# Two of four groups' first layer norm applied on ScalarE, with the orders of all engines written anew

## The chip, the cores and the metric

The kernel runs on the 8 cores of one Trainium2 chip. Each core takes 8 of the 64 batch elements and no core talks to another. The metric is the device time of the slowest core in microseconds, a median over runs.

## The reference, cut to what matters

Every one of the 64 elements is a 128x128 tile: 128 tokens of 128 features. Four residual layers follow one another, each behind a layer norm without scale and offset.

```python
def layernorm(x, eps=1e-5):
    return (x - mean(x)) / sqrt(var(x) + eps)          # over the 128 features
def gnn0(x, adj):                                      # per element
    h = (1 + eps) * x + adj @ x
    return relu(h @ W1 + b1) @ W2 + b2                 # 128 -> 256 -> 128
def ffn0(x):                                           # 8 experts of 256, the 2 best of 8 gates are summed
    mask = one_hot(top_k(x @ Wg + bg, 2)).sum()
    return sum(mask[e] * (gelu(x @ W1[e] + b1[e]) @ W2[e] + b2[e]) for e in range(8))
# gnn1: normalised graph layers over 25 of the tokens, in 5 overlapping node groups
# ffn1: 8 experts of 128 with softmax weights of the 2 best, plus the normed input itself
x = x + gnn0(layernorm(x), adj)
x = x + ffn0(layernorm(x))
x = x + gnn1(layernorm(x), adj)
x = x + ffn1(layernorm(x))
```

## The kernel before

**Work.** A core holds its 8 elements as 4 groups of 2 tiles (`GROUPS`, `SIZE`). All arithmetic is fp32; products that need accuracy are split into a high and a low fp32r part, so one FFN chunk `z` is three matmuls (L866, L867, L870): high weights by high input, low weights by high input, high weights by low input. The main loop runs over `STEPS`: index 0 to 31 are the 8 experts of the first FFN for each of the 4 groups (two z chunks per expert), 32 to 47 the 8 experts of the second FFN for two packs of 3 tiles with the tokens outside the 25, 48 to 55 the same for the 2 tiles that collect the 25 core tokens. For step i TensorE makes the z chunks of step i and, two steps behind (`LAG`), the second products `y` (L892) of step i-2; ScalarE makes a GELU of each chunk (L426); VectorE adds `y` times the gate weight to the sum (`acc`, L591, one instruction per tile). z has 2 PSUM banks, y has 3, so z(i) waits for the GELU of two chunks before, and y(i) for the `acc` of step i-3.

**Orders.** There is one instruction stream per engine, written out by hand. Everything beside the main loop is a named step (`stats0`, `norm0`, `agg0`, `hid0`, `x1`, `xt0`, ...) that is called from a table per engine: `PE_PLACES`, `ACT_PLACES`, `DVE_PLACES`, `POOL_PLACES`. An entry ("norm0", 2, 1, 1) puts step norm0 of group 2 beside loop index 1, at its place 1 of 4; index -1 is ahead of the loop. Each engine works its stream in order, and semaphores tie the streams together. A step that waits holds back all that is behind it on its engine.

**The first layer, per group n.** `stats0` on VectorE takes mean and variance of the 2 tiles (L636, L639, L641), GpSimd raises the variance to -0.5 (`rstd`, L526), `norm0` on VectorE writes `normed0` as subtract and multiply, one instruction per tile (L647). `agg0` on TensorE multiplies by the adjacency (L909; groups 0 and 1 add (1+eps) x by a second product L912, groups 2 and 3 have it added into `adj` by VectorE's `eye`, L660). ScalarE copies to `agg0_t`; `hid0` (L919) and its ReLU (L439) follow, then the `x1` products (L935, L941; for group 0 the bias rows are the step `bias`, L930) and VectorE's residual add (L677, L680). For group 0 the two halves of hid0 are the steps `hid0` and `hid0_end`.

**Then** `stats1`, `norm1` (L636, L647) and `xt0`: TensorE transposes (L955), ScalarE copies `xt_hi`, VectorE subtracts to `xt_lo` (L687), and z can start. The expert weights are split in pieces: ScalarE copies `w_hi`, VectorE subtracts `w_lo` (`split`, L804). `score0` to `score2` (L967 and the chain of small VectorE instructions from L696 or L703) give the gate weights. Steps `warm` (L1060) multiply zeros into a spare bank so that TensorE is not idle; 46 of these matmuls stand ahead of loop index 2.

**The second graph layer** lies beside the second FFN: among others `conv` (TensorE L1039, VectorE L796, L799), `fuse` (TensorE L1047), `x3c` (VectorE L755), then `stats4`, `norm4`, `xt2`, `score2` for the last 8 steps.

## Time and profile before

| what | value |
|---|---|
| median of 3 runs | 122.13 us (121.71 to 123.09) |
| profiled execution, its own time | 121.25 us |
| its span, slowest core (core 5) | 119.5 us |
| spans of the 8 cores | 118.9 to 119.5 us |
| granted TensorE clock, mean | 1.00 |
| outside the span | 121.25 - 119.5 = 1.75 us |

All times in rows are microseconds from the span's start on the slowest core. Busy time of TensorE is modelled at its end, so neighbouring rows overlap by some 0.17 us; intervals between the starts of two rows are the better measure.

### The profile page before, as it was taken

What the parts mean: (1) busy time and instruction counts of PE and PEld (TensorE: products, weight loads), DVE (VectorE), ACT (ScalarE), POOL (GpSimd) and SP (SyncE); (2) the same over time, 40 slices, a digit from 0 to 9 for tenths busy, and PEclk for the clock granted to TensorE, in tenths of its full rate; (3) what the DMA queues carried; (4) which work ended last, traced back from release to release, by engine and by line L of the source; (5) the groups of instructions that cost most, each with busy time, mean ns of one, the idle gap of its engine ahead of it and who ended that gap; (6) DMA issues with size and microseconds to landing.
All of it is one profiled execution on the core that took longest, in us unless ns stands there. A gap on an engine that the chain in (4) does not pass through costs nothing.

```text
span 119.5 us, 2684 instructions; the slowest of 8 cores (118.9 to 119.5 us)
## 1 busy us (share of the span) xinstructions
PE 114.0 (95%) x905; PEld 108.5 (91%) x905; DVE 92.5 (77%) x383; ACT 59.5 (50%) x132; POOL 19.6 (16%) x32
## 2 busy tenths in 40 slices
PE   6699999999999999999999999999999999999990
PEld 4479899989999999999999999999899999989990
DVE  0568789587897884699487198869979879998992
ACT  3325478944663637447455674544360353144540
POOL 5222333004212010000053002000430200222000
PEclk9999999999999999999999999999999999999999
DMA  2798999950000000000000000000000000100101
GB/s 79 166 276 248 332 293 368 326 194 0 8 0 0 4 17 10 0 3 8 6 0 0 0 4 23 5 0 4 7 5 3 0 0 10 56 0 5 49 20 44
DMA packets 4953, 7.69 MB, mean 64 GB/s; under 512 B 596, under 2 KB 3052, under 8 KB 4812
## 3 DMA queue, kind: packets, MB, share of 16 engines
q1 hardware_dynamic: 4792, 7.42, 20.3%
q8 instruction: 7, 0.11, 0.4%
q10 hardware_dynamic: 148, 0.10, 0.3%
q14 instruction: 6, 0.05, 0.1%
HBM read 6.79 MB, written 0.52 MB: 61 GB/s over the span
## 4 chain that ended last, share of the span: by engine, by line
PE 87%; DVE 5%; DMA 3%; issue 1%; POOL 1%; DVEq 0%; POOLq 0%
PE y L892 34%; PE z L866 9%; PE z L870 9%; PE z L867 9%; DMA x_in<-in_x 3%; PE y L1060 2%; PE pa L1026 2%; DVE out_r L591 2%; PE pa L919 1%; PE pb L919 1%; PE pb L1017 1%; PE pa L1017 1%; PE pa L909 1%; PE pb L941 1%; PE pa L941 1%
## 5 line engine op out<-in xcount | busy, mean ns | idle before, releaser
L426 ACT ACTIVATE hid<-z,tiny 128x256 f32<-128x256 f32 (+1 forms) x88 | 43.0, 493 | 36.8 <-PE z L870 36.6
L892 PE MATMUL y<-stage,hid 128*128 128x128 f32 x384 | 57.6, 277 | 0.2
L892 PEld LDWEIGHTS y<-stage,hid 128*128 128x128 f32 x384 | 50.5, 191 | 1.3 <-issue 0.6
L866 PE MATMUL z<-xt_hi,w_hi 128*128 128x256 f32 (+1 forms) x88 | 33.0, 375 | 0.0
L870 PE MATMUL z<-xt_lo,w_hi 128*128 128x256 f32 (+1 forms) x88 | 25.7, 292 | 0.0
L867 PE MATMUL z<-xt_hi,w_lo 128*128 128x256 f32 (+1 forms) x88 | 25.7, 292 | 0.0
L591 DVE SCALAR_TENSOR_TENSOR x<-y,weights,x 128x128 f32<-128x128 f32 x58 | 17.6, 344 | 2.9 <-PE y L892 2.7
L526 POOL TENSOR_TENSOR rstd<-var_eps,pow_half 128x2 f32<-128x2 f32 (+2 forms) x13 | 10.6, 817 | 56.1 <-DVE var_eps L641 56.1
L866 PEld LDWEIGHTS z<-xt_hi,w_hi 128*128 128x128 f32 x88 | 16.9, 192 | 0.2
L867 PEld LDWEIGHTS z<-xt_hi,w_lo 128*128 128x128 f32 x88 | 16.9, 192 | 0.1
L870 PEld LDWEIGHTS z<-xt_lo,w_hi 128*128 128x128 f32 x88 | 16.6, 189 | 0.0
L591 DVE SCALAR_TENSOR_TENSOR out_r<-y,weights,out_r 128x128 f32<-128x128 f32 x48 | 13.8, 343 | 0.2
L1060 PE MATMUL y<-warm 128*128 128x256 bf16 x46 | 7.6, 315 | 1.1 <-DVE warm L836 1.1
L1060 PEld LDWEIGHTS y<-warm 128*128 128x128 bf16 x46 | 4.9, 113 | 2.3 <-DVE warm L836 1.1
L538 POOL TENSOR_TENSOR power<-pow_base,exponent 128x3 f32<-128x3 f32 (+1 forms) x3 | 2.4, 804 | 14.2 <-DVE exponent L709 14.2
L591 DVE SCALAR_TENSOR_TENSOR out_c<-y,weights,out_c 128x128 f32<-128x128 f32 x16 | 4.4, 344 | 0.2 <-PE y L892 0.2
L687 DVE TENSOR_TENSOR xt_lo<-pc,xt_hi 128x384 fp32r<-128x384 f32 (+1 forms) x3 | 1.5, 510 | 3.6 <-ACT xt_hi L417 3.6
L636 DVE BATCH_NORM_STATS2 stats<-x_in 128x6 f32<-128x128 f32 x8 | 1.9, 282 | 3.1 <-DMA x_in<-in_x 3.1
L804 DVE TENSOR_TENSOR w_lo<-stage,w_hi 128x512 fp32r<-128x512 f32 x6 | 4.1, 684 | 0.0
L417 ACT ACTIVATE w_hi<-stage 128x512 fp32r<-128x512 f32 x6 | 3.8, 626 | 0.0
L639 DVE BATCH_NORM_AGGREGATE mean_var<-stats 128x2 f32<-128x6 f32 x26 | 3.2, 165 | 0.4
L647 DVE TENSOR_SCALAR normed<-x_in,mean_var,rstd 128x128 f32<-128x128 f32 x8 | 2.4, 341 | 1.3 <-POOL rstd L526 1.3
(195 smaller groups left out, 145.8 us busy)
## 6 DMA issues: line engine op xcount, KB each, us to landing
stage<-in_e_w SPq DMA_DIRECT2D x12, 256.0 KB, 8.6
late_in<-in_late SPq DMA_DIRECT2D x1, 1408.0 KB, 13.1
x_in<-in_x SPq DMA_DIRECT2D x4, 128.0 KB, 4.7
adj<-in_adj SPq DMA_DIRECT2D x4, 128.0 KB, 5.0
b_diag<-in_b_diag SPq DMA_DIRECT2D x1, 384.0 KB, 9.4
out_rest<-out_r SPq DMA_DIRECT2D x2, 192.0 KB, 1.9
g_w<-in_g_w SPq DMA_DIRECT2D x2, 128.0 KB, 4.7
block<-in_block SPq DMA_DIRECT2D x1, 256.0 KB, 9.3
```

The costliest lines, as they stand in the source:

```text
L417: return nc.scalar.activation(dst, src, ACT.Copy)
L426: nc.scalar.activation(hid[:, q % HID_RING, 0:w], z[q % Z_RING][:, 0:w], ACT.Gelu, bias=bias)\
L526: nc.gpsimd.tensor_tensor(rstd[k][:, at], var_eps[k][:, at], pow_half[:, 0:at.stop - at.start], ALU.pow)\
L538: nc.gpsimd.tensor_tensor(power[k][:, at], pow_base[:, 0:at.stop - at.start], exponent[k][:, at], ALU.pow)\
L591: return V.scalar_tensor_tensor(out=to, in0=y_bank(i, part)[rows, j * P:(j + 1) * P], scalar=weights[kind][rows, n, 0, j, e:e + 1], in1=sr ...
L639: V.bn_aggr(mean_var[k][:, b, :], stats[k][:, b, :]).then_inc(ln[k]["moments"], 1)
L804: V.tensor_tensor(w_lo[:, at], stage[:, i, :], w_hi[:, at].bitcast(F32), ALU.subtract)\
L866: mm(dst, w_hi[:, cols], xt_hi[kind][:, span], start=True, stop=False)
L867: mm(dst, w_lo[:, cols], xt_hi[kind][:, span], start=False, stop=False)
L870: mm(dst, w_hi[:, cols], xt_lo[kind][:, span], start=False, stop=True).then_inc(s["z_ready"], 1)
L892: last = mm(y_bank(i, part)[:, j * P:(j + 1) * P], hid[:, q % HID_RING, j * P:(j + 1) * P], stage[:, piece, at:at + P], start=(c == 0), st ...
L1060: mm(y[1][:, 0:2 * P], warm[:, 0:P], warm[:, :], start=True, stop=True)
```

## The change

`norm0` of groups 1 and 2 (`BY_ACT`) is split between two engines: VectorE makes one small instruction per group, `shift = -mean * rstd` (128x2), and ScalarE writes the two `normed0` tiles as `Identity(rstd * x + shift)`. TensorE's agg0 of these groups waits for the new semaphore `act_normed`. Groups 0 and 3 are as before. All tables of places are written anew; the number of matmuls, the number of warm matmuls and the DMA queue are unchanged.

```diff
+BY_ACT = (1, 2)
+        shift = sb("shift", [P, B])
@@ ScalarE
+            def norm0(n):
+                act.wait_ge(s["shift_done"], BY_ACT.index(n) + 1)
+                for b in range(n * SIZE, (n + 1) * SIZE):
+                    nc.scalar.activation(normed[0][:, b, :], x_in[:, b, :], ACT.Identity, bias=shift[:, b:b + 1],
+                                         scale=rstd[0][:, b:b + 1]).then_inc(s["act_normed"], 1)
@@ VectorE, norm_apply(k, n)
                 dve.wait_ge(ln[k]["rstd"], n + 1)
+                if k == 0 and n in BY_ACT:
+                    V.scalar_tensor_tensor(out=shift[:, at], in0=mean_var[0][:, at, 0], scalar=-1.0, in1=rstd[0][:, at],
+                                           op0=ALU.mult, op1=ALU.mult).then_inc(s["shift_done"], 1)
+                    return
@@ TensorE, agg0(n)
-                    pe.wait_ge(ln[0]["normed"], b + 1)
+                    if n in BY_ACT:
+                        pe.wait_ge(s["act_normed"], BY_ACT.index(n) * SIZE + k + 1)
+                    else:
+                        pe.wait_ge(ln[0]["normed"], (n - sum(m < n for m in BY_ACT)) * SIZE + k + 1)
@@ the tables, two lines of each for the pattern
-    ("x1", 1, -1, 0), ("xt0", 0, -1, 0), ("warm", 13, -1, 0), ("agg0", 2, -1, 0), ("warm", 14, -1, 0),
+    ("xt0", 0, -1, 0), ("x1", 1, -1, 0), ("score0", 0, 0, 3), ("hid0", 2, 1, 2), ("rows0", 0, 3, 1),
```

**TensorE before group 1's agg0.** `pa`, `pb`, `pc`, `y0`, `y2` are PSUM banks. Before, from the bias rows on:

```order
L930 MATMUL y0<-b2_row,ones_r 128x128
L930 MATMUL y2<-b2_row,ones_r 128x128
L1060 MATMUL y1<-warm 128x256 x2
L919 MATMUL pa<-agg0_t,g0_w1 128x256
L919 MATMUL pb<-agg0_t,g0_w1 128x256
```

and now, from the end of group 0's agg0 to the first product of group 1's:

```order
L1077 MATMUL y1<-warm 128x256 x4
L936 MATMUL pa<-agg0_t,g0_w1 128x256
L1077 MATMUL y1<-warm 128x256 x2
L936 MATMUL pb<-agg0_t,g0_w1 128x256
L1077 MATMUL y1<-warm 128x256 x2
L947 MATMUL y0<-b2_row,ones_r 128x128
L947 MATMUL y2<-b2_row,ones_r 128x128
```

The bias rows (L930, now L947) went from ahead of group 0's hid0 products (L919, now L936) to behind them, and two pairs of warm matmuls now stand between hid0 and group 1's agg0.

**TensorE just ahead of the first z.** Before, from the warm matmuls behind group 1's hid0:

```order
L1060 MATMUL y1<-warm 128x256 x12
L935 MATMUL pc<-b2_row,ones_r 128x256
L941 MATMUL pc<-g0_w2,hid0_t 128x128 x4
L955 MATMUL pa<-tiny,normed1 128x128 x2
L1060 MATMUL y1<-warm 128x256 x2
L909 MATMUL pb<-adj,normed0 128x128 x2
L1060 MATMUL y1<-warm 128x256 x4
```

and now, from the warm matmuls ahead of it:

```order
L1077 MATMUL y1<-warm 128x256 x6
L936 MATMUL pc<-agg0_t,g0_w1 128x256 x2
L1077 MATMUL y1<-warm 128x256 x2
L926 MATMUL pb<-adj,normed0 128x128 x2
L1077 MATMUL y1<-warm 128x256 x4
L972 MATMUL pa<-tiny,normed1 128x128 x2
L952 MATMUL pc<-b2_row,ones_r 128x256
L958 MATMUL pc<-g0_w2,hid0_t 128x128 x4
```

Group 1's x1 (L935 and L941, now L952 and L958) went from ahead of group 0's transposes (L955, now L972) to behind them, agg0 of group 2 to ahead of them, and no warm matmul stands any longer between the transposes and z.

**ScalarE in the same stretch.** Before, from group 0's first ReLU:

```order
L439 ACTIVATE hid0_t<-pa,tiny 128x256
L439 ACTIVATE hid0_t<-pb,tiny 128x256
L417 ACTIVATE agg0_t<-pc 128x256
L417 ACTIVATE w_hi<-stage 128x512
L439 ACTIVATE hid0_t<-pc,tiny 128x256 x2
```

and now:

```order
L449 ACTIVATE hid0_t<-pa,tiny 128x256
L442 ACTIVATE normed0<-x_in,shift,rstd0 128x128 x2
L449 ACTIVATE hid0_t<-pb,tiny 128x256
L421 ACTIVATE agg0_t<-pc 128x256
L442 ACTIVATE normed0<-x_in,shift,rstd0 128x128 x2
L421 ACTIVATE w_hi<-stage 128x512
```

The two new applications of a pair each (L442) stand between the two ReLUs (L439, now L449) of group 0, and between group 1's `agg0_t` and the first weight split.

**VectorE around conv and x3c** (loop index 41 to 45; `out_r` rows are acc, y0, y1, y2 its banks). Before:

```order
L591 SCALAR_TENSOR_TENSOR out_r<-y0,weights1,out_r 128x128
L796 TENSOR_TENSOR conv<-pa,late_in 128x512
L799 TENSOR_SCALAR conv<-conv 128x512
L591 SCALAR_TENSOR_TENSOR out_r<-y0,weights1,out_r 128x128 x2
L591 SCALAR_TENSOR_TENSOR out_r<-y1,weights1,out_r 128x128 x3
L755 TENSOR_TENSOR x3c<-pb,x2c 128x256
L636 BN_STATS stats4<-x3c 128x6 x2
L639 BN_AGGR mean_var4<-stats4 128x2 x2
L641 TENSOR_SCALAR var_eps4<-mean_var4 128x2
L591 SCALAR_TENSOR_TENSOR out_r<-y2,weights1,out_r 128x128 x3
L591 SCALAR_TENSOR_TENSOR out_r<-y0,weights1,out_r 128x128
L647 TENSOR_SCALAR normed4<-x3c,mean_var4,rstd4 128x128 x2
```

and now:

```order
L810 TENSOR_TENSOR conv<-pa,late_in 128x512
L813 TENSOR_SCALAR conv<-conv 128x512
L601 SCALAR_TENSOR_TENSOR out_r<-y0,weights1,out_r 128x128 x3
L601 SCALAR_TENSOR_TENSOR out_r<-y1,weights1,out_r 128x128 x3
L769 TENSOR_TENSOR x3c<-pb,x2c 128x256
L646 BN_STATS stats4<-x3c 128x6 x2
L649 BN_AGGR mean_var4<-stats4 128x2 x2
L651 TENSOR_SCALAR var_eps4<-mean_var4 128x2
L601 SCALAR_TENSOR_TENSOR out_r<-y2,weights1,out_r 128x128 x3
L661 TENSOR_SCALAR normed4<-x3c,mean_var4,rstd4 128x128 x2
```

One acc tile that stood ahead of conv (L796, now L810) is now behind it, so six and not five stand between conv and x3c (L755, now L769), and norm4 (L647, now L661) has three and not four ahead of it.

## Rows read from the trace of the kernel before

**Rows 1.** Page, part 1: busy us of each engine, share of the span, instructions.
```profile
PE 114.0 (95%) x905; PEld 108.5 (91%) x905; DVE 92.5 (77%) x383; ACT 59.5 (50%) x132; POOL 19.6 (16%) x32
```

**Rows 2.** Waits of TensorE over the span: total us, times, longest.
```profile
PE pb L967 <- DVE xt_lo L687: 0.3, 1, 0.3
```

**Rows 3.** Timeline of TensorE, start of the program: start us, us, engine, line, operation.
```profile
8.04 0.60 PE L919 MATMUL pa<-agg_t,g_w 128*128 128x256 f32 x2
...
9.07 0.46 PE L909 MATMUL pc<-adj,normed 128*128 128x128 f32 x2
...
10.03 1.06 PE L941 MATMUL y<-g_w,hid_t 128*128 128x128 f32 x8
...
11.79 1.47 PE L1060 MATMUL y<-warm 128*128 128x256 bf16 x12
13.19 0.38 PE L935 MATMUL pc<-b_row,ones_r 2*128 2x256 f32 x1
...
14.50 0.38 PE L955 MATMUL pa<-tiny,normed 128*128 128x128 f32 x2
...
15.74 0.36 PE L866 MATMUL z<-xt_hi,w_hi 128*128 128x256 f32 x1
...
19.07 0.61 PE L892 MATMUL y<-stage,hid 128*128 128x128 f32 x4
```

**Rows 4.** Timeline of ScalarE, same stretch.
```profile
7.34 0.38 ACT L417 ACTIVATE agg_t<-pa 128x256 f32<-128x256 f32 x1 [2.71 <-PE pa L912]
...
14.92 0.38 ACT L417 ACTIVATE xt_hi<-pa 128x256 fp32r<-128x256 f32 x1 [1.57 <-PE pa L955]
```

**Rows 5.** ScalarE groups by shape, 0 to 19 us: busy us, mean ns, idle before.
```profile
L417 ACT ACTIVATE w_hi<-stage 128x512 fp32r<-128x512 f32 x3 | 1.9, 627 | 0.0
...
L439 ACT ACTIVATE hid_t<-pa,tiny 128x256 f32<-128x256 f32 x1 | 0.5, 473 | 1.0 <-PE pa L919 1.0
```

**Rows 6.** Timeline of VectorE, start of the program.
```profile
10.68 0.29 DVE L677 TENSOR_TENSOR x<-y,x_in 128x128 f32<-128x128 f32 x1 [0.23 <-PE y L941]
...
12.20 0.69 DVE L804 TENSOR_TENSOR w_lo<-stage,w_hi 128x512 fp32r<-128x512 f32 x1
13.48 0.60 DVE L647 TENSOR_SCALAR normed<-x,mean_var,rstd 128x128 f32<-128x128 f32 x2 [0.59 <-POOL rstd L526]
```

**Rows 7.** Timeline of GpSimd, start of the program.
```profile
7.84 0.70 POOL L526 TENSOR_TENSOR rstd<-var_eps,pow_half 128x2 f32<-128x2 f32 x1 [2.20 <-DVE var_eps L641]
...
12.38 1.07 POOL L526 TENSOR_TENSOR rstd<-var_eps,pow_half 128x2 f32<-128x2 f32 x1 [1.15 <-DVE var_eps L641]
```

**Rows 8.** Chain that ended last, 85 to 86.5 us.
```profile
84.91 0.34 PE y L892 x3
...
85.78 0.05 issue
85.83 0.68 PE y L892 x4
```

**Rows 9.** Chain that ended last, around TensorE's conv product.
```profile
97.84 0.89 PE pa L1039 x8
```

**Rows 10.** Timeline of VectorE, 97 to 110 us.
```profile
98.92 0.68 DVE L796 TENSOR_TENSOR conv<-pa,late_in 128x512 f32<-128x512 f32 x1
...
99.97 1.38 DVE L591 SCALAR_TENSOR_TENSOR out_r<-y,weights,out_r 128x128 f32<-128x128 f32 x5
101.38 0.42 DVE L755 TENSOR_TENSOR x3c<-pb,x2c 128x256 f32<-128x256 f32 x1
...
102.72 1.13 DVE L591 SCALAR_TENSOR_TENSOR out_r<-y,weights,out_r 128x128 f32<-128x128 f32 x4
103.77 0.60 DVE L647 TENSOR_SCALAR normed<-x3c,mean_var,rstd 128x128 f32<-128x128 f32 x2
...
106.72 0.19 DVE L703 TENSOR_REDUCE score<-pb 128x16 f32<-128x32 f32 x1
```

**Rows 11.** Timeline of GpSimd, same stretch.
```profile
102.89 0.70 POOL L526 TENSOR_TENSOR rstd<-var_eps,pow_half 128x2 f32<-128x2 f32 x1 [8.59 <-DVE var_eps L641]
```

More of the change, by code:

```diff
@@ L324, in program @@
             agg1_ps agg1_done hid1_ps hid1_b_done hid1_done supp_t_ps supp_t_done supp_ps supp_done
-            conv_ps conv_b_done conv_done fuse_ps x3c_done stored""".split()
+            shift_done act_normed conv_ps conv_b_done conv_done fuse_ps x3c_done stored""".split()
         s = {n: sem(n) for n in names}
@@ L492, in split @@
                 copy(w_hi[:, i * PIECE:(i + 1) * PIECE], stage[:, i, :]).then_inc(s["w_hi_done"], 1)
-            steps = {"agg0": agg0, "hid0": hid0, "hid0_end": lambda n: hid0_half(n, 1),
+            steps = {"norm0": norm0, "agg0": agg0, "hid0": hid0, "hid0_end": lambda n: hid0_half(n, 1),
                      "xt0": lambda n: xt(0, n), "xt1": lambda n: xt(1, n), "xt2": lambda n: xt(2, n),
```

16 lines of the change are left out of this document (9 added, 7 removed), and 59 rows, old and new, of tables (ACT_PLACES, DVE_PLACES, PE_PLACES, POOL_PLACES).

## The prediction

> **What bounds the kernel now.** I read the busy times first: TensorE is busy for 95% of the span, VectorE for 77% [rows 1]. Then TensorE's waits: after the first matmuls it waits once in the middle of the program, 0.3 us for `xt_lo` of the last stage [rows 2]. So from the first `z` to about 100 us the end is set by the sum of matmuls, which the change leaves as it is. What can move are three places. One is the start, up to the first `y` at 19.07 [rows 3], where TensorE works in a chain with the others and fills its gaps with warm matmuls. One is around 85.8 us, where `y` comes late [rows 8]. The last is the stretch behind `x3c` at 101.38, where VectorE works with hardly a gap until the last gate scores at 106.72 [rows 10]. I read the start as a timeline of each engine, and the other two as a chain and as VectorE's timeline.
>
> **The change, part by part. The start.** In the kernel before, group 0's hid0 products begin at 8.04, group 1's agg0 at 9.07, group 0's x1 products at 10.03, and group 1's hid0 ends where the 12 warm matmuls begin, at 11.79 [rows 3].
>
> Now hid0 has no bias rows ahead of it. It waits only for `agg0_t`, done at 7.34 + 0.38 = 7.72 [rows 4], so it starts at 7.77. Behind it come its two halves (0.44 each, half of the 128-row pair's price before), four warm matmuls and the bias rows. Twelve warm matmuls take 13.19 - 11.79 = 1.40, or 0.117 each, so four are 0.47; the bias rows I price like the 0.38 of L935 [rows 3], rounded to 0.36. Agg0 of group 1 starts at 7.77 + 0.88 + 0.47 + 0.36 = 9.48, which is 0.41 later than the 9.07 of before.
>
> Is its operand there? `rstd` of group 1 ends at 7.84 + 0.70 = 8.54 [rows 7]. The new `shift` is one small VectorE instruction, about 0.19 like the small reduction at 106.72 [rows 10], so ScalarE may start at 8.78, just as its first ReLU (8.26 + 0.47) ends. No row shows `Identity` on 128x128 with two operand columns. The copy of 128x512 takes 0.63 [rows 5] and that of 128x256 0.38 [rows 4], so 128 columns less are 0.12 and a 128x128 copy is 0.26. The ReLU with a bias column takes 0.47 against 0.38, so one column adds 0.09. The scale column adds between 0 and 0.09 again. The bounds of one tile are 0.35 and, if size saves nothing, 0.63 + 0.18 = 0.81; I take 0.44, since the step in the rows from 512 to 256 columns is a clear one. The two tiles are ready at 9.22 and 9.66. TensorE wants them at 9.48 and, two products on, at 9.93. So ScalarE's new work is covered with 0.27 to spare: the cover is TensorE's own hid0, warm matmuls and bias rows.
>
> A rule of the Trainium skill speaks against this move: "ScalarE: Activation LUTs", section "Rules for kernel authors", says to give additions and multiplications to VectorE, and its section "What ACT_TABLE_LOAD costs" gives an ACTIVATE 186 ns + 0.833 ns per element plus 93 ns per operand column, an estimate of 0.48 here. The rows agree with 93 ns for the bias column (0.09). By that rule the two tiles would lose about 0.2 against VectorE's 0.60 for two, and the time would be 122.3; by the rows it is hidden.
>
> The x1 products of group 0 then start at 10.03 + 0.41 = 10.44. VectorE's add at 10.68 and norm1 at 13.48 [rows 6] hang on them and move to 11.09 and 13.89. Group 2's `shift` stands ahead of that add: VectorE no longer spends 0.60 on normed tiles and begins group 2's statistics at 8.76. They take about 1.0, as just one such set stands between the adds (two from 10.68) and `w_lo` at 12.20 [rows 6]. So `rstd` starts near 9.75 and takes 0.70 to 1.07 [rows 7], and `shift` ends at 10.64 to 11.04, ahead of 11.09.
>
> The 1.07 is the instruction that ran beside VectorE's `w_lo` subtraction at 12.20 [rows 6, 7]; the new `rstd` of group 2 runs beside `eye`, which also reads two tensors from SBUF. The Trainium skill says the same in "GPSIMD Engine Reference", section "Key points": GpSimd shares its SBUF interfaces with VectorE instructions that have two SBUF inputs. By the rule the 1.07 holds and `shift` is ready 0.05 before the add; without it 0.45 before. The sum is the same only because x1 is later.
>
> Norm1's second tile ends at 13.89 + 0.60 = 14.49. TensorE has by then done x1 and hid0 (11.79 - 10.03 = 1.76, to 12.20), eight warm matmuls (0.94), agg0 of group 2 (0.45) and four warm ones (0.47): 14.06. So it waits some 0.3 for norm1 and ends the transposes at 14.65. Only then comes x1 of group 1, 14.50 - 13.19 = 1.31 [rows 3], and the first `z` starts at 15.96 against 15.74. Meanwhile `xt_hi` (0.38) and, behind the statistics of group 3, `xt_lo` get ready. From first `z` to first `y` it was 19.07 - 15.74 = 3.33 with two warm matmuls (0.23) in it; they are gone, so 3.10. First `y`: 15.96 + 3.10 = 19.06 against 19.07. **Start: 0.0.** The gap of the warm matmuls was closed, but the chain of group 0 grew by the same amount. Bounds: -0.4, if group 1's agg0 is not late, and +0.4, from ScalarE at 0.81 per tile: 8.78 + 1.62 - 9.93 = 0.47.
>
> **The loop.** VectorE is rid of 0.60 per group in the start, but TensorE is the bound there, so this buys nothing by itself. Around 85.8 the chain shows 0.05 of issue, and four passes of `y` that took 0.68, where three took 0.34, so four should take 0.45 [rows 8]: 0.28 lost, as the acc before was late. In the new order the low rows of the gate weights (about 0.3) stand earlier, in a gap of VectorE, and the acc comes 0.3 earlier. I take **-0.2** (bounds 0 and -0.28).
>
> **Around conv.** TensorE's product ends at 97.84 + 0.89 = 98.73 [rows 9], VectorE began conv at 98.92 behind an acc tile. Now the tile stands behind. Conv can start at 98.78 - 0.2 = 98.58. It takes 99.97 - 98.92 = 1.05; six acc tiles follow at 1.38 / 5 = 0.276 each, 1.66, not five: x3c at 98.58 + 1.05 + 1.66 + 0.03 = 101.32 against 101.38 [rows 10]. Most of the 0.2 is lost here: **-0.06** is left.
>
> **Behind x3c.** Norm4 began at 103.77 behind four tiles; behind three it could begin at 102.72 + 0.83 = 103.55, but `rstd` ends at 102.89 + 0.70 = 103.59 [rows 11]. VectorE idles some 0.08 and then has the same 12 tiles, norm and `xt_lo` as before up to the scores: **+0.08**. TensorE's 0.3 of waiting [rows 2] goes, as a `z` now stands between transposes and scores. But this hands nothing on: the next `y` wait for acc tiles behind VectorE's gate chain, which starts when VectorE is free. All the rest is the same work.
>
> **Sum**: 0.0 (start) + the -0.2 of the loop, which ends as -0.06 at x3c, + 0.08 = +0.02 us. On the profiled execution: span 119.5 + 0.02, plus the same 1.75 around it, 121.3 against 121.25. The median before is 122.13, 0.88 above that execution; I carry the difference over: **122.1 us**. One per cent, 1.2 us, is about what a measurement of this kernel can tell from no change.
>
> **The rivals.** *TensorE leads the end.* If VectorE keeps up behind conv (its acc tiles have slack that the rows don't show), the -0.28 at 85.8 is kept, the 0.3 of waiting for `xt_lo` goes too, and so does TensorE's slow restart behind it (0.2 to 0.3, like the 0.68 against 0.45 above): -0.85, or 121.3 us. With the start's -0.4 it is -1.25, 120.9 us. For it speaks TensorE's 95%; against it VectorE's gapless row of tiles from 98.92 to 103.77.
>
> *ScalarE on the path, slower than before.* ScalarE now stands between `rstd` and agg0. It decides from 0.57 per tile on (8.78 + two tiles beyond 9.93). At 0.81 it is 0.47 at agg0 of group 1; in group 2 the pair pushes the first `w_hi` copy past the time at which VectorE wants to split it, ahead of norm1: 0.2 more. +0.7, or 122.8 us. Against it stands the clear slope of the copies.
>
> *An acc late in the loop, slower by over 1%.* VectorE's stream was written anew; a piece the size of `w_lo` (0.69 [rows 6]) put ahead of an acc that a `y` needs costs up to its length each time, since TensorE has no gap to give back. Two such pieces give +1.4, or 123.5 us. For it speaks only that hardly a step kept its place; against it, y may run up to three steps ahead of acc.
>
> **How the numbers follow.** The forecast, within 0.4 of 122.1, has 0.66; the faster rival 0.15, a third of it beyond 1%; ScalarE on the path 0.12; the late acc 0.07. Faster by over 1%: 0.06. Slower by over 1%: 0.07 for the acc and 0.01 of ScalarE's case, 0.08. Within 1%: 0.86. The range must hold the start's bounds, the faster rival and ScalarE's case, and the spread of a median whose runs reach from 121.71 to 123.09: 121.2 to 123.2.
>
> **What would show each step.** In the changed profile: agg0 of group 1 starting near 9.5 and not held by ScalarE; `Identity` tiles near 0.44; transposes of group 0 near 14.4 waiting for norm1; first `z` near 16.0 and first `y` near 19.1; no short `y` stall near 85.8; x3c near 101.3; norm4 released by GpSimd; no wait of TensorE for `xt_lo` of the last stage, and yet gate scores on VectorE near 106.7. I am wrong if the first `y` moves by more than 0.5, if a wait inside the loop appears, or if VectorE has gaps behind conv.

## The result, and the profile after

The changed kernel took 122.41 us (median of 20 runs, 122.05 to 122.62), the kernel before 121.92 on the same chip (20 runs, 121.50 to 123.09): ratio 1.0041, 95% interval 1.0028 to 1.0053. It is slower, by a little. On a second chip the two gave 1.0088 (1.0056 to 1.0121), and on a third the changed kernel needed 124.33 beside 121.51, there at a lowered TensorE clock. The forecast of "no change" did not hold; 122.41 lies inside the range of 121.2 to 123.2.

The work is the same, and TensorE is as full as before [rows 1]:

```profile
PE 115.3 (96%) x905; PEld 108.6 (90%) x905; DVE 92.9 (77%) x381; ACT 61.2 (51%) x136; POOL 18.8 (16%) x32
```

Of TensorE's waits (core 5) that for the last `xt_lo` [rows 2] is gone, one of 0.4 us for an accumulation in the last stage, at 111.45, has come, and one for norm1 in the start:

```profile
PE y L1077 <- DVE warm L850: 1.1, 1, 1.1
PE y L906 <- DVE out_r L601: 0.4, 1, 0.4
PE pa L972 <- DVE normed L661: 0.2, 1, 0.2
```

TensorE's timeline of the start, core 5 of the changed kernel (start, duration, engine, line, operation), answers [rows 3]:

```profile
1.06 5.72 PE L1077 MATMUL y<-warm 128*128 128x256 bf16 x26 [1.06 <-DVE warm L850]
6.58 0.59 PE L926 MATMUL pa<-adj,normed 128*128 128x128 f32 x2
...
8.31 0.70 PE L936 MATMUL pa<-agg_t,g_w 128*128 128x256 f32 x2
...
9.06 0.60 PE L936 MATMUL pb<-agg_t,g_w 128*128 128x256 f32 x2
9.50 0.38 PE L1077 MATMUL y<-warm 128*128 128x256 bf16 x2
9.81 0.43 PE L947 MATMUL y<-b_row,ones_r 2*128 2x128 f32 x2
10.17 0.49 PE L926 MATMUL pc<-adj,normed 128*128 128x128 f32 x2
...
11.17 1.06 PE L958 MATMUL y<-g_w,hid_t 128*128 128x128 f32 x8
...
15.02 0.59 PE L972 MATMUL pa<-tiny,normed 128*128 128x128 f32 x2 [0.17 <-DVE normed L661]
...
16.75 0.36 PE L880 MATMUL z<-xt_hi,w_hi 128*128 128x256 f32 x1
...
19.97 0.60 PE L906 MATMUL y<-stage,hid 128*128 128x128 f32 x4
```

Group 1's agg0 starts at 10.17, group 0's x1 at 11.17, the first `z` at 16.75 and the first `y` at 19.97: 1.10, 1.14, 1.01 and 0.90 later than in [rows 3]. The head of this timeline is the part I had not looked at. Group 0's normed tiles are made from 5.29 on, but TensorE begins group 0's agg0 at 6.58, since 26 warm matmuls stand ahead of it, not 22. The first row below is VectorE of core 5: half a microsecond behind its start TensorE could have begun, at 5.8 (in the kernel before it was 0.49 behind). The other two are TensorE of core 2, where the same matmuls are done sooner:

```profile
5.29 0.60 DVE L661 TENSOR_SCALAR normed<-x_in,mean_var,rstd 128x128 f32<-128x128 f32 x2 [0.60 <-POOL rstd L536]
```
```profile
1.06 4.86 PE L1077 MATMUL y<-warm 128*128 128x256 bf16 x26 [1.06 <-DVE warm L850]
5.83 0.46 PE L926 MATMUL pa<-adj,normed 128*128 128x128 f32 x2
```

The same 26 warm matmuls took 5.72 us on one core and 4.86 on another; later in the program twelve took 1.40, 0.12 each [rows 3]. Single records show why. The starts of the warm matmuls lie 0.213 apart at first and 0.109 later. On core 2 the step comes behind the 19th, on core 5 all 26 are at 0.213. That is half the pace, as at the lower of TensorE's two levels (1.2 against 2.4 GHz), although the granted clock reads 1.00 all through. A core that is slow for longer pays more for every warm matmul ahead of agg0: in the changed kernel agg0 begins 2.44 behind the first statistics on four cores, at 2.68 on one and at 3.01 to 3.23 on three.

The places that I had priced elsewhere came out near their prices. ScalarE's new tiles on core 5, between the two ReLUs:

```profile
9.05 0.47 ACT L449 ACTIVATE hid_t<-pa,tiny 128x256 f32<-128x256 f32 x1 [0.79 <-PE pa L936]
9.42 0.87 ACT L442 ACTIVATE normed<-x_in,shift,rstd 128x128 f32<-128x128 f32 x2
10.19 0.46 ACT L449 ACTIVATE hid_t<-pb,tiny 128x256 f32<-128x256 f32 x1
```

VectorE around conv (core 5), which answers [rows 10], is 0.9 to 1.1 later throughout, but of the same length:

```profile
99.80 0.69 DVE L810 TENSOR_TENSOR conv<-pa,late_in 128x512 f32<-128x512 f32 x1
...
100.87 1.64 DVE L601 SCALAR_TENSOR_TENSOR out_r<-y,weights,out_r 128x128 f32<-128x128 f32 x6
102.43 0.41 DVE L769 TENSOR_TENSOR x3c<-pb,x2c 128x256 f32<-128x256 f32 x1
...
104.66 0.60 DVE L661 TENSOR_SCALAR normed<-x3c,mean_var,rstd 128x128 f32<-128x128 f32 x2
...
107.83 0.18 DVE L717 TENSOR_REDUCE score<-pb 128x16 f32<-128x32 f32 x1
```

From x3c to the last scores it is 5.40 us, against 5.34 in [rows 10]: the +0.08 forecast there.

**One table for all kernels.** A core's first statistics start between 3.0 and 4.0 us, at another time in every execution, since they wait for the input. So I count from each core's first statistics (VectorE, `stats<-x_in`), and take the mean over eight cores of the profiled execution. Span is the mean over all timed executions, of cores whose granted clock stayed at 1.00 (0.995 or more). g0 and g1 are groups 0 and 1, "xt0" is the start of group 0's transposes.

```
kernel               span    agg0 g0  agg0 g1  x1 g0   xt0     first z
before               119.27   2.39     5.38     6.34   10.81   12.05
changed              120.15   2.72     6.21     7.20   11.05   12.78
changed, 2nd chip    120.11   2.79     6.22     7.21   11.06   12.80
new_start            120.39   -        -        -      -       -
new_rest             119.38   2.39     5.47     6.40   10.87   12.11
warm_late            119.81   2.46     6.03     7.02   10.97   12.61
norm_on_vector       120.01   2.63     6.08     7.08   11.11   12.85
gap                  119.80   2.44     6.05     7.01   10.97   12.60
gap_vector           119.74   2.48     5.36     6.30   10.74   12.47
gap_first            119.68   2.44     5.95     6.97   11.02   12.66
second_on_scalar        -     2.46     5.41     6.36   10.31   11.85
second_copies_late      -     2.44     5.46     6.42   10.38   11.91
before_warm_early    119.02   2.78     5.63     6.57   10.73   11.97
before_between       119.51   2.36     5.83     6.83   10.98   12.22
before_one_on_scalar 119.71   2.40     6.04     7.00   11.47   12.71
trim                 118.94   2.43     5.45     6.37   10.53   11.77
before_dense         119.49   2.40     5.56     6.50   10.97   12.21
```

The kernel before has 119.25 to 119.28 in all five sets, on four chips, so 0.1 is a difference in the span. The other columns are one execution each, and in them the input of group 1 also comes at another time: its statistics start 2.9 to 3.3 us behind the first ones on the mean, so in "agg0 g1" 0.2 can be the input's. Two things can be read. In most kernels the span follows the last column: at full clock it is 103.73 us from the first `z` to the end before, and 103.71 to 103.79 in new_rest, warm_late, norm_on_vector, the three gap kernels, before_warm_early and before_between. Exceptions are before_one_on_scalar (103.62), before_dense (103.94) and the changed kernel (103.98, told below). And the changed kernel's +0.73 at the first `z` is, column by column, +0.33, +0.50, +0.03, -0.62 and +0.49.

### The profile page after: what moved, and what is told of

Same layout as the page of the kernel before. It is cut to its first block, busy times and chain, and to the rows that moved or that the text cites. A ratio compares the mean times of both kernels' runs of the same rounds, so it can differ in the third digit from the quotient of the medians.

```text
span 120.6 us, 2687 instructions; the slowest of 8 cores (119.7 to 120.6 us)
## 1 busy us (share of the span) xinstructions
PE 115.3 (96%) x905; PEld 108.6 (90%) x905; DVE 92.9 (77%) x381; ACT 61.2 (51%) x136; POOL 18.8 (16%) x32
## 4 chain that ended last, share of the span: by engine, by line
PE 70%; DMA 10%; DVE 8%; SPq 6%; issue 2%; ACT 1%; POOL 1%; DVEq 0%
PE y L906 30%; DMA b_diag<-in_b_diag 10%; PE z L880 9%; PE z L881 8%; PE z L884 8%; DVE out_r L601 3%; SPq L370 3%; PE pa L1043 2%; SPq L367 1%; SPq L366 1%; PE pb L1034 1%; PE pa L1034 1%; PE pb L958 1%; PE pa L958 1%; ACT b_part L421 1%
## 5 line engine op out<-in xcount | busy, mean ns | idle before, releaser
L536 POOL TENSOR_TENSOR rstd<-var_eps,pow_half 128x2 f32<-128x2 f32 (+2 forms) x13 | 10.0, 776 | 59.6 <-DVE var_eps L651 59.6
L560 POOL TENSOR_TENSOR raised<-safe_degree,pow_half 128x4 f32<-128x4 f32 x1 | 1.0, 1008 | 12.5 <-DVE safe_degree L780 12.5
## 6 DMA issues: line engine op xcount, KB each, us to landing
stage<-in_e_w SPq DMA_DIRECT2D x12, 256.0 KB, 10.5
```

The source lines that it names most:

```text
L536: nc.gpsimd.tensor_tensor(rstd[k][:, at], var_eps[k][:, at], pow_half[:, 0:at.stop - at.start], ALU.pow)\
```

## The experiments

**Start or rest.** The first set cuts the change at loop index 17 and takes single parts back.

new_start: the changed kernel up to index 17, behind it the orders of before.

> The changed kernel's code and its orders up to loop index 17 (the norms of groups 1 and 2 on ScalarE, warm matmuls 5 and 6 ahead of group 0's aggregation, ScalarE's copies of the biases earlier), and the orders of the kernel before behind index 17. Theory (the loss is at the start: group 0's aggregation starts 0.3 to 0.7 us late behind 26 warm matmuls, and ScalarE's early copies wait for DMAs): +0.5 to +0.7 us against the kernel before, ratio 1.004 to 1.006, since the loop's gain of 0.2 to 0.3 behind index 17 is given back; group 1's aggregation in the residual stream starts at 9.3 to 10.2 us instead of 8.8. Rival (the loss is in the loop's and the tail's new orders): ratio 0.999 to 1.001.

new_rest: the kernel before, with the new orders behind index 17.

> The kernel before with its norms on VectorE and its orders up to loop index 17, and the changed kernel's orders behind index 17. Theory (the loss is at the start): the loop behind index 17 and its end keep what they gained, so -0.1 to -0.3 us, ratio 0.997 to 0.999. Rival (the loss is in the loop's and the tail's new orders): +0.3 to +0.5 us, ratio 1.003 to 1.004, with TensorE's small waits in the tail of the layer's loop as in the changed kernel.

warm_late:

```diff
-    ("warm", 5, -1, 0), ("warm", 6, -1, 0), ("agg0", 0, -1, 0), ("warm", 7, -1, 0), ...
+    ("agg0", 0, -1, 0), ("warm", 7, -1, 0), ... ("warm", 5, -1, 0), ("warm", 6, -1, 0), ("xt0", 0, -1, 0),
```

> The changed kernel with one edit: warm pairs 5 and 6 (four matmuls) from ahead of group 0's aggregation to just ahead of its first transposes, where they stand in the kernel before or near it. Theory: on the cores where the aggregation of group 0 started late (6.5 us against normed rows ready at 5.7) it starts 0.4 to 0.7 us earlier, group 1's at 8.8 to 9.2, and the time falls by 0.2 to 0.5 us against the changed kernel, ratio to the kernel before 1.000 to 1.002. Rival (the norm on ScalarE sets the start): group 1's aggregation stays at 9.3 to 10.2 and the ratio at 1.003 to 1.005.

norm_on_vector:

```diff
-BY_ACT = (1, 2)
+BY_ACT = ()
```

> The changed kernel's orders with the one change of code taken back: the first norms of groups 1 and 2 are applied by VectorE as before, at the place that its order gives them. Theory (ScalarE's norm is off the path): the same as the changed kernel within 0.15 us, ratio 1.003 to 1.005, or a little slower (VectorE then has two more tiles ahead of its additions). Rival (ScalarE's norm is what costs: the Identity pair takes 0.87 us for two tiles and the GELUs behind it start late): ratio 0.999 to 1.001.

new_start's profiled execution took 643 us and is of no use for times. Measured: new_start 1.0148 (1.0114 to 1.0182), new_rest 1.0015 (0.9982 to 1.0047), warm_late 1.0094 (1.0063 to 1.0125), norm_on_vector 1.0103 (1.0068 to 1.0137). The loss is in the start; the rest neither costs nor gives. But three ratios are above what any theory said. In these three kernels the granted clock of all four cores of one die falls to 0.81 from about 22 us on, in all 17 executions but the one of 643 us, for a mean of 0.99 and 1.0 us (warm_late: 120.81 on that die, 119.81 on the other). In the kernel before a whole die had a lowered clock in 1 of 17, and pairs of cores had 0.992 or 0.993 in five. Cores at full clock give what was asked: new_start +1.1, warm_late 0.34 below the changed kernel, norm_on_vector 0.14 below. That new_start is 0.24 longer than the changed kernel at full clock, while new_rest costs 0.1, is not explained: no trace shows it. The warm pairs ahead of agg0 are one part of the loss, and ScalarE's norm is not the rest of it. Yet it is worth something too: with it on VectorE, three cores had norm1 late (TensorE waited 0.6 to 0.8 for it, 0.2 on the others) and the first `z` with it.

**TensorE's own order.** What was left in warm_late is between agg0 of group 0 (2.46, as before) and of group 1 (6.03 for 5.38): the warm pair between the halves of hid0, and the warm pair and bias rows behind them. The second set takes them away; three warm pairs are left out.

```diff
-    ("warm", 5, -1, 0), ("warm", 6, -1, 0), ("agg0", 0, -1, 0), ("warm", 7, -1, 0), ("warm", 8, -1, 0),
-    ("hid0", 0, -1, 0), ("warm", 9, -1, 0), ("hid0_end", 0, -1, 0), ("warm", 10, -1, 0), ("bias", 0, -1, 0),
-    ("agg0", 1, -1, 0), ("x1", 0, -1, 0), ...
+    ("agg0", 0, -1, 0), ("warm", 5, -1, 0), ("bias", 0, -1, 0), ("hid0", 0, -1, 0), ("hid0_end", 0, -1, 0),
+    ("agg0", 1, -1, 0), ("x1", 0, -1, 0), ...
```

> The changed kernel again, beside runs of the kernel before on the same chip. Reading so far: both groups of cores without a clock dip are 0.9 us longer than in the kernel before, and all of it arises ahead of the first matmul of the loop (first z 12.8 us behind the first statistics, 12.05 before). Expected: mean span of cores whose granted clock stayed at 1.00 about 120.15, against 119.25 before; ratio 1.004 on a chip where no die shows a lowered clock, about 1.010 where the four cores of one die fall to a mean granted clock of 0.99 in it as in the runs with the new start so far. Rival (the difference is one of chips and of a lucky execution of the kernel before): spans within 0.2 us of each other.

> The changed kernel with another order of TensorE ahead of its first transposes: nothing but five warm pairs ahead of group 0's aggregation (pair 6, which waits for group 0's reciprocal deviations, goes behind), one warm pair and the bias product in the wait for the aggregation's copy, the aggregation of group 1 right behind the first layer of group 0, and three of the seventeen warm pairs left out (they write to scratch, nothing of the result is left out). ScalarE's norm stays where it is, between the two GELUs. Theory (TensorE's own order of warm pairs and bias costs the +0.7 us): group 1's aggregation 5.6 to 5.8 us behind the first statistics instead of 6.2 (then ScalarE's two norms hold it), the first z at 11.8 to 12.1, spans of undipped cores 119.2 to 119.5, 0.7 to 1.0 below the changed kernel. Rival (ScalarE's norm is what makes group 1 late): first z stays at 12.5 or later, span 119.9 or more.

gap_vector is gap with `BY_ACT = ()`; gap_first is gap with `("norm0", 1, -1, 0)` ahead of ScalarE's `("hid0", 0, -1, 0)`.

> As gap, but with the first norms of groups 1 and 2 on VectorE. Theory: with TensorE's order out of the way ScalarE's norm (two tiles in 0.87 us behind a GELU) is what holds group 1's aggregation, so here it starts at 5.1 to 5.3 us behind the first statistics, but VectorE then has 1.2 us more ahead of the additions and the first z comes at 11.5 to 12.0: 0.0 to 0.3 us below gap. Rival (VectorE is the tight engine of the start, as the run norm_on_vector showed on three of its cores): first z 0.1 to 0.4 us later than in gap.

> As gap, but ScalarE's norm of group 1 stands ahead of both GELUs of group 0's first layer instead of between them. Theory: group 1's aggregation at 5.2 us behind the first statistics, GELUs 0.4 to 0.8 later, the x1 product at 6.4 (the GELUs hold it): same as gap within 0.15 us. Rival (the GELUs are the tighter chain): first z 0.2 to 0.4 us later than in gap.

On this chip every core kept its clock, in all four kernels and in the kernel before. after_again 1.0088 (1.0056 to 1.0121), gap 1.0040 (1.0025 to 1.0055), gap_vector 1.0039 (1.0024 to 1.0053), gap_first 1.0033 (1.0019 to 1.0047). So the changed kernel is 0.9% slower on this chip, where no clock falls. gap wins back a third of the span's loss, and its first `z` (12.60) is the one that its rival had named. Its rows (core 3) say why; GpSimd, VectorE, ScalarE and TensorE:

```profile
7.38 0.70 POOL L536 TENSOR_TENSOR rstd<-var_eps,pow_half 128x2 f32<-128x2 f32 x1 [1.93 <-DVE var_eps L651]
8.11 0.16 DVE L657 SCALAR_TENSOR_TENSOR shift<-mean_var,rstd 128x2 f32<-128x2 f32 x1 [0.81 <-POOL rstd L536]
8.79 0.47 ACT L449 ACTIVATE hid_t<-pa,tiny 128x256 f32<-128x256 f32 x1 [0.83 <-PE pa L936]
9.16 0.87 ACT L442 ACTIVATE normed<-x_in,shift,rstd 128x128 f32<-128x128 f32 x2
9.79 0.46 PE L926 MATMUL pc<-adj,normed 128*128 128x128 f32 x2 [0.60 <-ACT normed L442]
```

With TensorE out of the way, agg0 of group 1 waits for ScalarE on all eight cores, and on seven of them the norm stands behind a ReLU that ends later than `shift`, here by 1.0. gap_first takes the ReLU away (core 0, ScalarE then TensorE):

```profile
8.38 0.88 ACT L442 ACTIVATE normed<-x_in,shift,rstd 128x128 f32<-128x128 f32 x2 [1.08 <-DVE shift L657]
9.02 0.46 PE L926 MATMUL pc<-adj,normed 128*128 128x128 f32 x2 [0.50 <-ACT normed L442]
```

`rstd` ended at 8.15 there, and from its end to agg0 it is 0.86 to 0.87 on every core; in gap it is 1.18 on the mean. The table shows only 0.1 of that gain, as group 1's `rstd` was 0.22 later in this execution of gap_first. The theory had agg0 at 5.2 and x1 at 6.4 (5.95 and 6.97 measured); 5.2 leaves only 0.3 for this handoff. The time was the same as gap's within 0.15, as it said. Now see gap_vector (core 1, VectorE then TensorE), where the norm begins as soon as `rstd` is there:

```profile
8.39 0.60 DVE L660 TENSOR_SCALAR normed<-x_in,mean_var,rstd 128x128 f32<-128x128 f32 x2 [0.82 <-POOL rstd L535]
...
10.85 0.60 DVE L660 TENSOR_SCALAR normed<-x_in,mean_var,rstd 128x128 f32<-128x128 f32 x2 [0.59 <-POOL rstd L535]
11.37 0.48 DVE L690 TENSOR_TENSOR x<-y,x_in 128x128 f32<-128x128 f32 x2
```
```profile
8.89 0.46 PE L925 MATMUL pc<-adj,normed 128*128 128x128 f32 x2
```

`rstd` ended at 8.36 there and agg0 began 0.53 later. On VectorE group 1 is at 5.36 instead of 6.05. But group 2's norm, at 10.85, then stands ahead of the x additions, which could have begun at 10.5, and most of the gain is lost. The rival that I had written for gap_vector (VectorE is the tight engine) and the theory are both half right: with TensorE's short order ScalarE's norm costs 0.7 at agg0 of group 1 (0.3 for the longer handoff, the rest for the ReLU ahead of it) and earns 0.5 in group 2 (3.95 instead of 4.43 from x1 to the transposes).

**The two causes put into the kernel before, and the norm split.**

second_on_scalar is gap with `BY_ACT = (2,)`.

> As gap (TensorE's start in the order gap, aggregation, five pairs ahead), but with ScalarE applying only the norm of group 2; that of group 1 is on VectorE, as before. Theory (group 1's norm costs 0.4 us more on ScalarE, from the reciprocal deviation to the aggregation 0.90 against 0.53 in gap and gap_vector; group 2's norm on VectorE stands ahead of group 0's additions and holds them 0.5 us in gap_vector): group 1's aggregation at 5.3 to 5.4 us behind the first statistics, additions right behind their products, first z at 11.9 to 12.1, mean span 119.1 to 119.3, ratio 0.998 to 1.001. Rival (ScalarE's norm of group 2 holds the GELUs of group 1 and so the second group): first z as in gap_vector, 12.4 to 12.6, span 119.7.

before_warm_early:

```diff
-    ("agg0", 0, -1, 0), ("warm", 5, -1, 0), ("bias", 0, -1, 0), ("warm", 6, -1, 0), ("hid0", 0, -1, 0),
+    ("warm", 5, -1, 0), ("warm", 6, -1, 0), ("agg0", 0, -1, 0), ("warm", 7, -1, 0), ("bias", 0, -1, 0),
+    ("warm", 8, -1, 0), ("hid0", 0, -1, 0),
```

> The kernel before with one edit: warm pairs 5 and 6 ahead of group 0's aggregation, pairs 7 and 8 in their places behind it. Theory: 0.2 to 0.4 us longer on the mean of the cores, aggregation of group 0 at 2.4 us behind the first statistics on some cores and at 2.8 to 3.2 on others (2.39 on average before, 2.72 to 2.79 in the changed kernel), ratio 1.002 to 1.004. Rival (the time ahead of the loop has slack there): ratio 0.999 to 1.001.

before_between:

```diff
-    ("agg0", 0, -1, 0), ("warm", 5, -1, 0), ("bias", 0, -1, 0), ("warm", 6, -1, 0), ("hid0", 0, -1, 0),
-    ("hid0_end", 0, -1, 0), ("agg0", 1, -1, 0), ...
+    ("agg0", 0, -1, 0), ("warm", 5, -1, 0), ("warm", 6, -1, 0), ("hid0", 0, -1, 0), ("warm", 7, -1, 0),
+    ("hid0_end", 0, -1, 0), ("warm", 8, -1, 0), ("bias", 0, -1, 0), ("agg0", 1, -1, 0), ...
```

> The kernel before with one edit: a warm pair between the halves of group 0's first layer, a warm pair and the bias product behind them, as in the changed kernel (pairs 5 and 6 fill the wait in which the bias stood). Theory: group 1's aggregation at 5.9 us behind the first statistics instead of 5.4, its x1 product 0.5 later, mean span 0.4 to 0.6 us longer, ratio 1.003 to 1.005. Rival (TensorE's own order costs nothing, group 1's norm or another engine ends last): ratio 0.999 to 1.001.

before_one_on_scalar: the code of the changed kernel with `BY_ACT = (1,)` and the orders of before, `("norm0", 1, -1, 0)` between ScalarE's two ReLUs.

> The orders of the kernel before with the code of the changed one, ScalarE applying the norm of group 1 alone, between the two GELUs of group 0. Theory (that norm comes to lie on the path as soon as TensorE's order leaves it there): group 1's aggregation 0.3 to 0.6 us later than before, 5.7 to 6.0 behind the first statistics, mean span 0.3 to 0.6 us longer, ratio 1.003 to 1.005. Rival (off the path, as predicted): ratio 0.999 to 1.001.

before_one_on_scalar 1.0060 (1.0035 to 1.0085): agg0 of group 1 at 6.04, TensorE waits 0.6 to 0.9 for ScalarE's `normed`, the first `z` is 0.66 later and the span +0.44 (behind the first `z` it is 0.1 shorter, for a reason that stays open). As the theory had it, the moved norm is a loss in group 1. before_between 1.0022 (1.0003 to 1.0041): agg0 of group 1 at 5.83, x1 0.49 later, as expected, but the span only +0.24. before_warm_early was even faster, 0.9981 (0.9966 to 0.9997), though agg0 of group 0 went from 2.39 to 2.78 as expected. The theory failed on the sum, and the table shows where: from x1 to the transposes they take 4.16 and 4.15 us instead of 4.47. In both, four of the twelve warm matmuls that stood ahead of group 1's x1 have moved ahead of group 0's x1. The twelve of [rows 3] had outlasted the wait that they were to fill.

second_on_scalar had its first `z` at 11.85, the earliest so far, and took 123.63 (ratio 1.0147): the clock fell on both dies in all eight executions (core 6 kept it in two of them). Its first `z` is 0.75 ahead of gap's, from which it differs in group 1's norm alone, and 0.62 ahead of gap_vector's, from which it differs in group 2's. On core 7 one more thing happened, visible on ScalarE, then TensorE, then in two-us stretches (busy us of each engine, granted clock, DMA):

```profile
16.66 0.63 ACT L421 ACTIVATE w_hi<-stage 128x512 fp32r<-128x512 f32 x1 [1.92 <-DMA stage<-in_e_w]
```
```profile
17.71 0.39 PE L880 MATMUL z<-xt_hi,w_hi 128*128 128x256 f32 x1 [1.45 <-ACT hid L430]
```
```profile
18.00:20.00 2.00, 2.00 (x9) 1.81 (x9) 1.56 (x12) 1.24 (x4) 0.00 (x0) 0.55 1.12 356
20.00:22.00 2.00, 2.00 (x11) 1.83 (x10) 0.00 (x0) 0.61 (x2) 0.00 (x0) 0.60 1.08 413
22.00:24.00 2.00, 2.00 (x20) 2.00 (x20) 1.19 (x4) 2.00 (x5) 0.00 (x0) 1.00 0.97 297
```

The new order puts ScalarE's copy of the third weight piece ahead of the first GELUs. Where its DMA is late, the GELUs wait behind it; TensorE stood for 1.45 us, and then had a granted clock of 0.55 to 0.60 (half speed, 1.2 GHz, for most of it) for some 4 us. The changed kernel carries the same copy, and that of the biases, in a milder form (core 0, ScalarE twice, then TensorE):

```profile
16.35 0.63 ACT L421 ACTIVATE w_hi<-stage 128x512 fp32r<-128x512 f32 x1 [0.57 <-DMA stage<-in_e_w]
...
20.62 1.06 ACT L421 ACTIVATE b_part<-b_diag 96x1024 fp32r<-96x1024 f32 x1 [0.51 <-DMA b_diag<-in_b_diag]
...
22.09 0.39 PE L880 MATMUL z<-xt_hi,w_hi 128*128 128x256 f32 x1 [0.33 <-ACT hid L430]
```

From the first `z` to the end its cores 0 and 7 took 104.64 and 104.48, the six others 103.75 to 103.81; in after_again it was core 2 alone, 104.45. The `z` of core 0 fall behind those of core 5 by 0.24 at the first of these waits and by 0.57 at the second, and nowhere else.

**What stayed open: the copies, the clock, and a shorter start.**

after_copies_late:

```diff
-    ("split", 2, -1, 0), ("agg0", 2, 0, 3), ("b2", 0, 2, 1), ("split", 3, 2, 2), ("rows0", 0, 3, 1),
+    ("agg0", 2, 0, 3), ("split", 2, 0, 3), ("split", 3, 2, 2), ("b2", 0, 3, 1), ("rows0", 0, 3, 1),
```

second_copies_late is second_on_scalar with the same edit. after_third is the changed kernel again. trim is the kernel before with warm pairs 7 and 8 empty:

```diff
-WARM = (14,) + (2,) * 16
+WARM = (14,) + (2,) * 6 + (0,) * 2 + (2,) * 8
```

> The changed kernel once more, on the chip of the three others. Expected: cores at full clock 0.8 to 0.9 us longer than in the kernel before, first z 12.7 to 12.9 us behind the first statistics. If the lowered clock of the start belongs to the new orders and the chip, and this is such a chip, whole dies are at a mean clock of 0.98 to 0.99 and the ratio is 1.010 to 1.016; else 1.007 to 1.009.

> The changed kernel with two of ScalarE's copies back at their places in the kernel before: the third piece of the expert weights behind the first GELUs and the copy of the transposed aggregation instead of ahead of both, the bias copy one expert later. Theory (they wait for DMAs and hold GELUs on some cores): the time from the first z to the end 103.75 us on every core instead of 103.85 to 103.99, 0.1 to 0.25 us off the mean span, ratio to the kernel before 0.001 to 0.002 below that of the changed kernel. Rival (chance of those two profiles): no difference.

> The kernel before with two of its warm pairs (7 and 8, four matmuls that write to scratch) left out of the twelve matmuls that stand ahead of group 1's x1 product. Theory (in before_warm_early and before_between the span from group 0's x1 product to its transposes was 4.16 us instead of 4.47, since eight warm matmuls fit in the wait and twelve don't): 4.16 here too, first z 11.75 behind the first statistics, mean span 0.3 us shorter, ratio 0.997 to 0.998. Rival (the additions behind it wait for something else, or the clock falls with less of TensorE's work): ratio 0.999 or more.

> As second_on_scalar (the norm of group 2 alone on ScalarE, TensorE's short start), with the two copies of ScalarE late as in after_copies_late. Theory: no core stops for 1.4 us at its second z; first z 11.5 to 12.0 behind the first statistics, cores at full clock 118.9 to 119.1 us; on a chip where the new start goes with a lowered clock it is still 1 us or more slower than the kernel before (ratio 1.01), elsewhere 0.997 to 0.999. Rival (the lowered clock came from that stop): no lowered clock on any chip, ratio 0.997 to 0.999.

trim is faster than the kernel before: 121.18, ratio 0.9963 (0.9941 to 0.9985), cores 0.31 shorter, first `z` at 11.77, and 4.16 from x1 to the transposes, as expected. It is the fastest version found. Its TensorE (core 0) now reaches group 1's x1 with next to no time lost:

```profile
11.82 1.04 PE L1060 MATMUL y<-warm 128*128 128x256 bf16 x8
12.91 0.38 PE L935 MATMUL pc<-b_row,ones_r 2*128 2x256 f32 x1
13.22 1.16 PE L941 MATMUL pc<-g_w,hid_t 128*128 128x128 f32 x8
14.21 0.38 PE L955 MATMUL pa<-tiny,normed 128*128 128x128 f32 x2
```

The other three had the lowered clock on both dies in every execution: after_third 124.33, after_copies_late 124.39, second_copies_late 123.55 (1.0146). So the 1.45 us stop did not cause it, and whether late copies are worth 0.1 can't be read from cores at another clock. The changed kernel (after_third, core 4) beside trim (core 4), both on this chip:

```profile
20.00:22.00 2.00, 2.00 (x20) 2.00 (x19) 1.78 (x9) 2.00 (x5) 0.00 (x0) 1.00 1.09 400
...
24.00:26.00 2.00, 2.00 (x14) 1.72 (x13) 0.76 (x4) 1.12 (x3) 0.00 (x0) 0.81 0.54 197
```
```profile
20.00:22.00 2.00, 2.00 (x20) 2.00 (x20) 0.72 (x4) 1.67 (x4) 0.00 (x0) 1.00 1.09 369
...
24.00:26.00 2.00, 2.00 (x13) 1.59 (x13) 1.68 (x5) 0.83 (x3) 0.00 (x0) 1.00 0.68 247
```

Behind the stretch's length stand TensorE, its weight loads, VectorE, ScalarE and GpSimd. Just ahead of the fall VectorE (1.78 against 0.72) and ScalarE (2.00 against 1.67) are busier. The last set tested that.

before_dense: the kernel before with ScalarE's bias copy and fourth weight piece at `("b2", 0, 2, 1), ("split", 3, 2, 2)` and VectorE's diagonal and norm of group 3 earlier.

> The kernel before with the work of VectorE and ScalarE ahead of loop index 4 drawn together as in the changed kernel: ScalarE's bias copy and its copy of the fourth weight piece one to two experts earlier, VectorE's diagonal and norm of group 3 earlier. TensorE's order is untouched. Theory (the clock falls where all engines and the DMAs are busy at once, around 20 to 22 us): on a chip of the kind of the third and fourth set, whole dies at a mean clock of 0.97 to 0.99 in all or nearly all runs and a ratio of 1.008 to 1.02; on another chip, no change (0.999 to 1.001). Rival (TensorE's own order in the start, or the missing pauses of it, lowers the clock): the clock as in the kernel before on any chip.

after_spread: the changed kernel with those copies at `("split", 2, 0, 3)`, `("b2", 0, 3, 1)`, `("split", 3, 4, 1)` and the diagonal behind the norm.

> The changed kernel with that work taken apart: ScalarE's third weight piece and bias copy as in after_copies_late, its fourth piece two experts later, behind the GELUs of the third group's first layer, and VectorE's diagonal of group 3 behind its norm. Theory: on a chip of the kind of the third and fourth set the clock stays at 1.00 on most cores and the ratio is 1.006 to 1.009 (the late start alone) instead of 1.02; on another chip 1.006 to 1.009. Rival: on such a chip the clock falls all the same, ratio 1.02.

On this fourth chip one die ran at a mean clock of 0.96 to 0.98 in all executions of the three kernels, the kernel before too (124.13; one of its executions took 397.5). In before_dense it falls from some 63 us on. So only the other die can be compared as a whole. There before_dense kept 1.00 and after_spread fell to 0.972 to 0.977 in all six executions. The early fall shows on both dies, though after_spread's stretch at 20 us is the emptier one:

```profile
20.00:22.00 2.00, 2.00 (x18) 1.86 (x18) 1.93 (x7) 2.00 (x5) 0.00 (x0) 1.00 1.07 362
22.00:24.00 2.00, 2.00 (x20) 2.00 (x19) 1.94 (x5) 1.49 (x6) 0.00 (x0) 1.00 0.97 294
```
```profile
20.00:22.00 2.00, 2.00 (x20) 2.00 (x19) 1.51 (x8) 1.49 (x3) 0.00 (x0) 0.97 1.05 352
22.00:24.00 2.00, 2.00 (x18) 2.00 (x17) 1.54 (x3) 2.00 (x7) 0.00 (x0) 0.81 0.99 313
```

The first pair is before_dense (core 5), the second after_spread (core 4). The theory of the dense stretch has fallen: a full stretch did not bring the fall, and an emptier one did not prevent it. At full clock before_dense takes 103.94 us from the first `z` to the end instead of 103.73.

## Why the prediction was wrong

- **Start: 0.0.** This is the step that failed. The forecast had the first `z` 0.22 later and the first `y` in its old place; they are 0.73 and 0.65 later (mean of eight cores), and 0.73 is most of the +0.88 of the span. Two of its terms were wrong. The chain began with group 0's `agg0_t`, "done at 7.34 + 0.38", a time copied from the kernel before, although the order had put two more warm pairs ahead of the agg0 that it hangs on. That term, absent, is +0.33 on the mean, 0.1 on some cores and 0.6 to 0.9 on others. warm_late took it back (2.46) and 0.34 us of span with it. And the time from agg0 of group 0 to that of group 1 was priced at +0.41 for the added warm pairs and bias rows and measured +0.50 (before_between, which has them alone: +0.47).
- **What followed from there was right.** From x1 at 10.44 to the transposes near 14.3 I had 3.9 (3.85 measured), with a wait of 0.3 for norm1 (0.2), and from them to the first `z` 1.7 (1.74). GpSimd's `rstd` of group 2 took 0.86 beside `eye`, between the 0.70 and the 1.07 of its rows, and `shift` was done ahead of the add.
- **First `y` 0.23 sooner behind the first `z`**: half of it came (3.22 us on core 5 instead of 3.33), but the time from the first `z` to the end did not get shorter. It was worth nothing.
- **ScalarE off the path**: right for the changed kernel, with less room than the 0.27 claimed. On core 0 the norm starts 5.16 behind the first statistics; with the 0.63 that gap has from there to agg0 TensorE could have begun at 5.79, and it began at 5.91. Identity took 0.39 to 0.48 per tile (0.87 for two); 0.44 was taken. The Trainium skill's "ScalarE: Activation LUTs", section "What ACT_TABLE_LOAD costs", gave an estimate of 0.48, and the rows lie at and below it. The section "Rules for kernel authors" of the same page of the Trainium skill gives additions and multiplications to VectorE: for group 1 the runs agree (before_one_on_scalar, +0.44), for group 2 they do not (second_on_scalar has the first `z` 0.6 ahead of gap_vector). My cover, TensorE's own late order, was itself the loss.
- **The loop: -0.2.** It measured -0.04, as new_rest shows. On core 1 of the kernel before and core 1 of new_rest the first `z` starts at 15.52 and 15.72, 0.20 later; the one behind the stretch of 85.8 us starts 0.16 later (rows below, in this order). The gap of 0.05 was the whole of it; the 0.68 for four passes against 0.34 for three, from which I worked out 0.28, gave nothing back.

```profile
91.81 0.42 PE L866 MATMUL z<-xt_hi,w_hi 128*128 128x384 f32 x1
```
```profile
91.97 0.42 PE L866 MATMUL z<-xt_hi,w_hi 128*128 128x384 f32 x1
```

- **Conv and x3c**: the stretch came out as forecast (+0.06 against +0.08), and the wait for `xt_lo` went without a gain, since one of 0.43 for an accumulation took its place, as written. From the first `z` on all of it sums to nothing, 103.73 before and 103.75 in new_rest.
- **Not in any rival**: the copies moved ahead of the GELUs, which on one or two cores of a profile wait for their DMA (0.7 to 0.8 us on those, some 0.2 of the profiled execution's mean span), and the clock. The slower rivals named ScalarE's norm and an accumulation; neither was it.

The recorded difference, 0.5 us or 0.4%, is thus less than the 0.9 us by which each core is slower. On the chips where clocks are on record the kernel before takes 121.8 to 122.5 when one pair of its cores has a clock of 0.993, and 121.2 to 121.9 when none has; on the chip of the result 9 of its 20 runs were at 122.0 or more. That this is why its median was 121.92 there was not shown, since its clocks are not on record.

## What to carry to other kernels

A filler that stands ahead of a product is not free because its engine waits there on the profiled core: count the fillers on the slowest of the cores, and check whether each still ends before what it waits for; here, two warm pairs less ahead of group 1's x1 gave 0.3 us, and two more ahead of group 0's agg0 took 0.3. An engine that is off the path only because another one is late comes onto it as soon as that one is put right: in gap ScalarE's norm cost 0.7. When a chain's first time is copied from the old trace, look at what the new order puts ahead of that first instruction. And counting from each core's first statistics made differences of 0.1 us visible that the totals of whole programs hid.

## What the runs showed of the hardware

- The granted clock of a whole die can fall to 0.81 for 5 to 16 us and return to 1.00 with TensorE as full as before: 1.0 us at a mean of 0.99, 2.0 us at 0.976. It depends on the chip (the changed kernel had it on one of its three, in all eight executions) and on the kernel: 46 of 46 executions of the seven kernels with the new orders in the start on the first and third of the chips of the experiments (without the one of 643 us), 6 of 108 of the other kernels there. It is not ScalarE's norm (norm_on_vector has the fall), not TensorE's stop at 16 us, not VectorE's and ScalarE's load at 20 to 22 us, and not the changed kernel's order of TensorE ahead of the transposes (second_on_scalar and second_copies_late have another one, and the fall). Which of the other new orders it is was not tried. The Trainium skill, "TensorE: Matmul & The Clock Gate", section "Seeing it yourself", tells of a peak-current limit that takes a whole die to 13/16 of the clock (81.2 %). The level agrees with the 0.81 here. The same section of the Trainium skill says that the limit holds while the load lasts. Here the measurement differs: the clock came back under the same load, and often only two cores of a die had the lower one.
- A TensorE that stood for 1.45 us had 0.55 to 0.60 of its clock for the next 4 us.
- The first 26 warm matmuls took 4.86 and 5.72 us on two cores of one execution. Their starts lie 0.213 apart at first and 0.109 later, with a granted clock of 1.00 in the rows, and the step comes at different matmuls on different cores.
- From the end of `rstd` on GpSimd to TensorE's first use of the norm: 0.53 us over VectorE (gap_vector), 0.86 over VectorE's `shift` and ScalarE where nothing stands ahead (gap_first).
